# A new plan for preparing X in the first 40 turns of a graph layer with a mixture of experts

### What does this kernel compute?

```
x1 = layernorm(x)                            # x: 4096 x 128, f32
for (u, W, b, eps) in ((x1, W1, b1, eps1), (x2, W2, b2, eps2)):
    ax = adj @ u                             # adj: 4096 x 4096, f32
    h  = ax + (1 + eps) * ax
    for i in range(3): h = relu(h @ W[i].T + b[i])
x = x + concat(h_1, h_2) @ Wm.T + bm
x = x + top-2-of-8 mixture of feed-forward experts on layernorm(x)
```

### Which lines change?

The table of steps and the order of the first chunks are new; x2 runs two turns ahead and not four; the first chunk is loaded in two halves; small constants are loaded later, x group 1 earlier; the mean and variance of x group 1 are taken before the turns begin; TensorE begins with 20 products of constants whose result is overwritten.

```diff
-JOINT = [(0, 0), (0, 1), (1, 0), (0, 2), (0, 3), (1, 1), (0, 4), (0, 5), (0, 6), (0, 7), (1, 2), (0, 8), (0, 9),
-         (0, 10), (0, 11), (1, 3), (0, 12), (0, 13), (0, 14), (0, 15)] + [(1, c) for c in range(4, NC)]
+JOINT = [(0, 0), (0, 1), (1, 0), (1, 1), (0, 2), (0, 3), (1, 2), (0, 4), (0, 5), (0, 6), (0, 7), (1, 3), (0, 8), (0, 9),
+         (0, 10), (0, 11), (0, 12), (0, 13), (0, 14), (0, 15)] + [(1, c) for c in range(4, NC)]
-X_LOADS = {2: 2, 4: 3, 5: 4, 6: 5, 8: 6, 9: 7}
+X_LOADS = {2: 2, 4: 3, 6: 4, 7: 5, 9: 6, 10: 7}
+WARM = 20
+FIRST_X2 = 2
-X_STEPS = {0: [(SQUARE, 1), (HIGH2, 1), (ROOT, 1)], 1: [(SCALE, 1), (HIGH2, 2)], 2: [(NORM, 1)], 3: [(HIGH, 1)],
-           4: [(SQUARE, 2), (HIGH2, 3)], 5: [(SQUARE, 3)], 6: [(ROOT, 2)], 7: [(SCALE, 2)], 8: [(NORM, 2)], 9: [(HIGH, 2)],
-           10: [(SQUARE, 4), (NORM, 3)], 11: [(SQUARE, 5), (HIGH2, 4)], 12: [(ROOT, 3), (HIGH, 3)], 13: [(SCALE, 3)],
-           14: [(NORM, 4)], 15: [(HIGH, 4)], 16: [(HIGH2, 5)], 17: [(NORM, 5)], 18: [(SQUARE, 6)],
-           19: [(HIGH, 5), (SQUARE, 7)], 20: [(ROOT, 4)], 21: [(SCALE, 4), (HIGH2, 6)], 22: [(NORM, 6)], 24: [(HIGH, 6)],
-           26: [(NORM, 7), (HIGH2, 7)], 28: [(HIGH, 7)]}
+X_STEPS = {0: [(HIGH2, 1), (ROOT, 1), (SCALE, 1)], 1: [(NORM, 1)], 2: [(HIGH, 1)],
+           3: [(SQUARE, 2)], 4: [(SQUARE, 3), (HIGH2, 2)], 5: [(ROOT, 2)], 6: [(SCALE, 2)], 7: [(NORM, 2)],
+           8: [(HIGH, 2)], 9: [(HIGH2, 3)], 10: [(NORM, 3), (SQUARE, 4)], 11: [(HIGH, 3), (SQUARE, 5)], 12: [(ROOT, 3)],
+           13: [(SCALE, 3), (HIGH2, 4)], 15: [(NORM, 4)], 16: [(HIGH, 4)], 17: [(HIGH2, 5)], 18: [(NORM, 5), (SQUARE, 6)],
+           19: [(HIGH, 5), (SQUARE, 7)], 20: [(ROOT, 4)], 21: [(SCALE, 4), (HIGH2, 6)], 22: [(NORM, 6)], 23: [(HIGH, 6)],
+           25: [(HIGH2, 7)], 26: [(NORM, 7)], 27: [(HIGH, 7)]}
...
             load_x(0)
-            load_chunk(0)
-            sp.dma_start(smallS[:, :], small).then_inc(small_in, 16)
-            sp.dma_start(wgS[:, :], wg).then_inc(small_in, 16)
+            sp.dma_start(raw[:, 0, 0:NB], adj[0, 0][:, 0:NB]).then_inc(raw_first, 16)
+            sp.dma_start(raw[:, 0, NB:KC * NB], adj[0, 0][:, NB:KC * NB]).then_inc(raw_in[0], 16)
+            sp.dma_start(xraw[:, 1, :], x[1]).then_inc(x_in[1], 16)
             load_chunk(1)
-            load_x(1)
+            sp.dma_start(x2raw[:, 1, :], x2[1]).then_inc(x2_in[1], 16)
             for m in range(2, FIRST_TURNS // KC + RAW):
                 load_chunk(m)
+                if m == 5:
+                    sp.dma_start(smallS[:, :], small).then_inc(small_in, 16)
+                    sp.dma_start(wgS[:, :], wg).then_inc(small_in, 16)
...
+            def warm_up():
+
+                pe.wait_ge(const_step, 4)
+                for _ in range(WARM):
+                    pe.matmul(tin[:, 0:P], f(ones[:, :]), f(ones[:, :]), start=True, stop=True)
+
             def gnn_first(s):
 
                 if s == 0:
                     pe.wait_ge(x2_lo, 1)
-                    for r in range(JT):
+                    for r in range(FIRST_X2):
...
-                    if s < JT:
+                    if s < FIRST_X2:
                         gnn_first(s)
                         return
...
             x_step(ROOT, 0)
-            adj_high(0, 0)
+            for k in range(FIRST_X2):
+                adj_high(0, k)
             x_step(NORM, 0)
-            adj_high(0, 1)
             x_step(HIGH, 0)
-            for k in range(2, AHEAD):
+            for k in range(FIRST_X2, AHEAD):
                 adj_high(0, k)
...
-            for k in range(2):
+            for k in range(FIRST_X2):
                 adj_low(0, k)
+            dve.wait_ge(x_in[1], 16)
+            squares(1, [xraw[:, 1, t * D:t * D + D] for t in range(JT)], 0, True)
             dve.wait_ge(x_hi, 1)
             nc.vector.tensor_tensor(Xl[:, 0:JT, 0:D], raw_x(0), f(high_x(0)), ALU.subtract).then_inc(x_lo, 1)
-            for k in range(2, AHEAD):
+            for k in range(FIRST_X2, AHEAD):
                 adj_low(0, k)
+            variance(1, JT)
```

More of the change, by code:

```diff
@@ L274, in gnn_mixture @@
         raw_in = [sem(f"raw_in{i}") for i in range(RAW)]
+        raw_first = sem("raw_first")
         xres_in, w_in, empty_out, keep_out = sem("xres_in"), sem("w_in"), sem("empty_out"), sem("keep_out")
@@ L733, in body @@
                         tiles(tile)
+            warm_up()
             pe.wait_ge(consts, CONSTS)
@@ L750, in adj_high @@
                 slot = (k // KC) % RAW
-                act.wait_ge(raw_in[slot], 16 * (m // RAW + 1) if isinstance(m, int) else
-                            16 * (NC // RAW * b + k // KC // RAW + 1))
+                if isinstance(b, int) and b == 0 and k == 0:
+                    act.wait_ge(raw_first, 16)
+                else:
+                    act.wait_ge(raw_in[slot], 16 * (m // RAW + 1) if isinstance(m, int) else
+                                16 * (NC // RAW * b + k // KC // RAW + 1))
                 wait(act, gnn_done, turn - RING + 1)
```

### What does the profiler show before the change?

How to read it: one execution, slowest core, us unless ns; L and a number is a source line. 1 busy time by engine, 2 the same in 40 slices (tenths; PEclk the granted TensorE clock), 3 DMA queues, 4 the chain that set the end, 5 groups by cost and what they waited for, 6 DMA issues and landing times.

```text
span 627.0 us, 9840 instructions
## 1 busy us (share of the span) xinstructions
PE 580.8 (93%) x2896; PEld 480.1 (77%) x2896; DVE 382.0 (61%) x1032; ACT 389.3 (62%) x753; POOL 202.4 (32%) x210
## 2 busy tenths in 40 slices
PE   4888999999999999999999999999999799999980
PEld 3656887887887888788788877878897679889870
DVE  5777767666666655765755577575465734444473
ACT  4576674665476566647556664755787657677650
POOL 3242601231310240122123016012255675556542
PEclk9999999999999999999999999999999989999996
DMA  8665654555664575556456666547677647787884
GB/s 311 225 203 169 199 177 142 174 183 177 179 196 145 174 218 157 174 174 198 136 188 204 192 197 190 162 162 220 207 223 237 195 146 230 260 261 220 261 304 152
DMA packets 46060, 124.27 MB, mean 198 GB/s; under 512 B 7136, under 2 KB 13024, under 8 KB 46016
## 3 DMA queue, kind: packets, MB, share of 16 engines
q1 hardware_dynamic: 41184, 113.84, 57.4%
q0 software_dynamic: 4544, 9.38, 4.1%
q10 hardware_dynamic: 288, 0.52, 0.2%
HBM read 106.02 MB, written 17.69 MB: 197 GB/s over the span
## 4 chain that ended last, share of the span: by engine, by line
PE 65%; DVE 11%; DMA 9%; ACT 5%; issue 5%; POOL 3%; SPq 1%; POOLq 0%; DVEq 0%; ACTq 0%
PE up L589 9%; PE up L591 8%; PE up L590 8%; PE acc L589 8%; PE acc L591 8%; PE acc L590 8%; PE ty L699 4%; DMA results<-tyr,xr 4%; DMA wbuf<-wraw 4%; PE lay L590 3%; PE lay L591 3%; PE lay L589 3%; DVE Al L887 2%; POOL results L549 2%; ACT Ah L744 1%
## 5 line engine op out<-in xcount | busy, mean ns | idle before, releaser
L887 DVE TENSOR_TENSOR Al<-raw,Ah 128x512 fp32r<-128x512 f32 x256 | 180.2, 724 | 74.4 <-ACT Ah L744 72.9
L744 ACT ACTIVATE Ah<-raw 128x512 fp32r<-128x512 f32 x256 | 157.3, 631 | 84.0 <-PE up L591 41.8
L589 PE MATMUL up<-Ah,Xh 128*128 128x512 f32 x256 | 103.7, 405 | 16.4 <-DVE Al L887 12.7
L549 POOL DMA_INDIRECT results<-tyr,xr x78 | 82.9, 1063 | 76.2 <-DVE tyr L1139 63.1
L589 PE MATMUL acc<-Ah,Xh 128*128 128x512 f32 x256 | 101.7, 397 | 0.7 <-DVE Al L887 0.7
L541 POOL DMA_INDIRECT slots<-rowsrc,slots x64 | 68.4, 1069 | 104.7 <-DVE slots L1033 82.8
L591 PE MATMUL up<-Ah,Xl 128*128 128x512 f32 x256 | 100.9, 394 | 0.0
L590 PE MATMUL up<-Al,Xh 128*128 128x512 f32 x256 | 100.8, 394 | 0.0
L591 PE MATMUL acc<-Ah,Xl 128*128 128x512 f32 x256 | 99.9, 390 | 0.0
L590 PE MATMUL acc<-Al,Xh 128*128 128x512 f32 x256 | 99.8, 390 | 0.0
L699 PE MATMUL ty<-th,wbuf 128*128 128x256 f32 x312 | 74.5, 382 | 0.0
(11 more groups left out here) (169 smaller groups left out, 846.6 us busy)
## 6 DMA issues: line engine op xcount, KB each, us to landing
raw<-adj_l SPq DMA_DIRECT2D x128, 512.0 KB, 3.5
wbuf<-wraw SPq DMA_DIRECT2D x39, 516.0 KB, 4.1
xr<-slots SPq DMA_DIRECT2D x39, 130.0 KB, 3.0
yin<-results SPq DMA_DIRECT2D x14, 256.0 KB, 5.3
slots<-empty SPq DMA_DIRECT2D x8, 390.0 KB, 4.5
xraw<-x_rows SPq DMA_DIRECT2D x8, 256.0 KB, 5.2
x2raw<-x_rows SPq DMA_DIRECT2D x8, 256.0 KB, 5.4
xres<-x_rows SPq DMA_DIRECT2D x8, 256.0 KB, 4.4
```

The source lines that it names most:

```text
L549: pool.indirect_dma_start(out=result_rows[:, :], in_=tyr[:, i % YR, a * D:a * D + D], in_offset=None, out_offset=bass.IndirectOffsetOnAxis ...
L589: pe.matmul(ps, wh, ih, start=start, stop=False)
L744: return nc.scalar.activation(dst, src, ACT.Copy)
L887: return nc.vector.tensor_tensor(dst, src, f(hi), ALU.subtract)
```

### How long did it take before?

| | us |
|---|---|
| median of 3 runs | 629.65 (629.25 to 630.3) |
| profiled execution, its time | 628.78 |
| its span | 627.0 |
| TensorE busy in the span | 580.8 (93%) |
| VectorE / ScalarE / GpSimd busy | 382.0 / 389.3 / 202.4 |
| TensorE busy, 0 to 30 us | 18.69 |
| TensorE busy, 30 to 60 us | 25.04 |
| TensorE busy, 60 to 100 us | 40.00 |
| first product of the kernel begins at | 8.29 |
| last of the constants that GpSimd writes by memset is written at | 1.54 |

### Faster or slower?

The edit hardly moved the run time (-0.32%).

The changed kernel takes 628.25 us (median of 20 runs, 626.13 to 630.41), the kernel before beside it 629.88 us (20 runs, 627.52 to 632.6). The ratio is 0.9968, interval 0.9954 to 0.9983: faster by 1.6 us in the medians and 2.0 us by the ratio, a quarter to a third of the 6.2 us that were forecast. The profiled execution took 628.12 us, with a span of 626.3 us (627.0 before).

A forecast was written before the change was run, and what follows sets the result against it. The prediction took TensorE to bound the kernel nearly everywhere except the first 60 us, where it goes hungry. Gains of 3.7 + 3.5 - 1 = about 6.2 us took 629.65 us to 623.4 us, range 619.8 to 627.5 us.

The forecast's parts named there:

- turn 0 of x begins at 10.8 us: Start: with two turns of x2 ahead, turn 0 of x can begin when low X is ready, at 10.8 us.
- the forecast's sum: Start: twenty products of constants at 0.43 us each from 1.5 us are over by 10.1 us and delay nothing.
- the ring of adjacency tiles is refilled 3.7 us earlier: Start: turn 0 of x ends at about 11.6 us, so ScalarE refills from there, not 15.35 us; gain 3.7 us.
- the fast step of TensorE counts: Start: TensorE already steps at 0.24 us, not 0.43 us, so turn 0 ends at about 11.6 us; part of 3.7 us.
- the relief of 3.5 us from low X comes through, less 1 us: Block 0: TensorE's two waits for low X, 3.5 us, go; perhaps 1 us is lost again as ScalarE awaits the variance.
- the term of 2.5 us: Block 0: the 3.5 us of low X waits taken as gone, less perhaps 1 us lost again.
- The strongest other way: Whole start bound by preparing engines and loads; waits only move, rearranged turns add 1.5 us: 631.2 us; slower given 0.05.
- what the start gains reaches the end: Behind 60 us TensorE is always busy, so the start's gain should reach the end; no separate size.

### Why was the prediction wrong?

**The main cause.** The change made the kernel 1.6 us faster, 628.25 us for 629.88 us, where 6.2 us were forecast. Up to 60 us the kernel is bound by a loop between ScalarE and VectorE (each waits for the other's result, in program order) and not by TensorE, and the new plan left the loop as long as it was: TensorE was 11.6 us over its own pace between its 24th and its 168th adjacency product before, and 11.7 us after. Two delays feed it. One is that roots and scales stand right behind the VectorE work they need, in engines that work in order: with the roots two turns behind the last statistics and not one the kernel took 620.8 us instead of 628.25 us, though that edit also cut the second delay, by 1.7 us. The other is that VectorE stands still while GpSimd subtracts: with memsets in place of those subtractions (low parts of X left out from group 1 on) it took 620.58 us. With both, TensorE was only 1.4 us over its pace and the kernel took 618.7 us. The first delay was there in both kernels; the second grew with the change, from 7.7 to 10.2 us of stand-still between 14 and 60 us.

**Right: turn 0 of x begins at 10.8 us.** It began at 10.87 us. The 20 products of constants were out of the way in time, too, but not by the forecast's sum. That had them at 0.43 us each until 10.1 us, and left out the two turns of x2 that follow: six steps of 0.23 us, which would have ended at about 11.5 us. In fact a product of constants (two entries in the trace) took 0.43 us up to 7.1 us and 0.22 us from there on, the last began at 8.5 us and the first adjacency product at 8.67 us (8.29 us before). That part was luck.

**Wrong: the ring of adjacency tiles is refilled 3.7 us earlier.** The step took it that ScalarE would be free as soon as TensorE had freed a tile. TensorE had, at about 11.8 us, but ScalarE stood before the root of x group 1 from 11.66 us for 1.71 us, and the tile began at 13.48 us instead of 15.35 us: 1.9 us, of which 1.3 to 1.5 us reached every later point. I read in the profile of before that ScalarE waits for the variance, and didn't ask where that wait would fall in the new order. It was there before as well, 2.37 us up to 13.93 us, but hidden, as TensorE freed the tile only just ahead of 15.35 us. With this root a turn later the tile did begin at 12.08 us, but TensorE's 24th adjacency product still came at 15.64 us for 15.69 us: VectorE was held up in a 128x4 instruction of the variance for 1.30 us, and only then made the low part of the tile in front of this one.

**Wrong within the same step: the fast step of TensorE counts.** The forecast had TensorE at its fast step, 0.23 us for a product and not 0.43 us, from the first turn of x on. It was, but with the 20 products of constants left out the kernel took 628.5 us and block 0 was summed only 0.16 us later. Of what the slow steps took, nearly all had been waiting time anyhow.

**Wrong: the relief of 3.5 us from low X comes through, less 1 us.** The forecast booked the time that TensorE had waited for GpSimd's low parts of X as gain. Those waits did go, but the stretch from the 24th to the 168th adjacency product took 44.55 us for 44.41 us before: the term of 2.5 us was nothing. But an engine's wait is not a delay of its own when the loop behind it is slower: TensorE waited for low X while the low parts of the adjacency, `Al`, caught up; without the one it waited for the other, 6.4 us for 4.3 us by the list of its waits. Without GpSimd's subtractions in either kernel the new plan was 4.1 us ahead of the old one (block 0 summed at 69.03 and at 73.17 us), with them 1.4 us. So about 2.7 us of what the plan is worth were given back, most likely to hold-ups of a kind that a reader could find in the profile of before: `Al` of 1.35 us beside others of 0.69 us, at a GpSimd subtraction.

**The strongest other way** was that the whole start is bound by the preparing engines and the loads, that later chunks land late and that the waits only move, for 631.2 us. The preparing engines and the moving waits are what happened. The loads weren't the limit, as in the changed kernel ScalarE waited for no chunk of adj in the first 70 us, so the lead of the start stayed and the kernel wasn't slower.

**Right: what the start gains reaches the end.** The lead of 1.44 us when block 0 is summed was 1.5 us at the first expert product at 447 us; the medians differ by 1.6 us (629.88 and 628.25).

### What carries over to other kernels?

Before a wait of the bounding engine is booked as gain, take it away in thought and ask what the engine would wait for next: if the chain of waits holds no instruction of that engine in the stretch, the gain is that of the loop in the chain and not of the wait. The chain of the kernel before said so ahead of the change: it has no TensorE from 15.26 to 58.76 us. In a plan of steps by turns, leave room between an engine's work and the step of another engine, working in order, that needs it; here two turns did better than one. And look at the durations of equal instructions: one that takes twice its usual time is held up by something, here a two-input subtraction on GpSimd, and a plan that moves those together can give back what it gains.

### What did the runs show of the hardware?

- A GpSimd subtraction of two tensors held up the VectorE instructions with two tensor inputs that began during it, small ones too; up to 62 us of the kernels before and after none of them ended before it did. A `mom` of 128x4 took 1.29 us for 0.16 us, a pair of `Al` 3.08 us for 1.3 us. GpSimd is drawn out too, from 1.30 to 1.74 us, where it meets them. A GpSimd memset of the same size takes 0.53 us and stretched no `Al`; but three 128x4 instructions of the variance took 0.44 to 0.58 us for 0.16 us beside the one at 12.36 us, the first of them with a single tensor input, in the changed kernel with memsets in place of the subtractions.
- In the kernel before, TensorE's first adjacency products step at 0.43 us for 512 columns and later ones at 0.23 us, with a granted clock of 1.00 in the rows of that stretch, so it is the step that shows it. The Trainium skill, page "TensorE: Matmul & The Clock Gate", section "Wait — 56ns, not 53.3ns?", has 426.7 ns for 512 columns at 1.2 GHz and 215.7 ns at 2.4 GHz; the first agrees with the 0.43 us here, the second is a little below the 0.227 us measured. With the constants from 1.58 us on no adjacency product has the slow step; the changed kernel without them has it up to about 12.6 us.
- Late in the kernel, where the experts run, the granted clock falls for a while, and not by the same in two kernels with the same work there. The stretch of 480 to 520 us, first in the kernel after, then in the one with the roots a turn later (the clock is the third number from the end):
```profile
480.00:520.00 40.00, 34.22 (x210) 30.33 (x210) 21.13 (x82) 24.00 (x59) 25.31 (x29) 0.91 0.57 173
```
```profile
480.00:520.00 40.00, 33.42 (x208) 29.62 (x207) 20.55 (x68) 25.93 (x63) 25.02 (x25) 0.96 0.60 183
```
  This may be part of the 4 us over which the times of one kernel spread; no run isolated it. For this reason the comparisons above rest on the traces of the first 80 us, and the medians are their check.
